# Second thought chain of a macaron layer: ring of four weight blocks, a block in every second step, outer weights read as bf16

### What is the reference?

```python
x = L0_attn_x                                     # [16, 2048, 2048] fp32
x = x + 0.5 * ffn(layernorm(x), weights)
x = x + attention(layernorm(x))                   # 16 heads, 4 kv heads, head size 128
x = x + 0.5 * ffn(layernorm(x), weights)          # the same weights again

def ffn(x, ...):
    x_norm = layer_norm(x, in_gamma, in_beta)
    thought = x_norm[:, -1, :] @ agg_w + agg_b    # last token of each sequence
    for _ in range(4):
        t = layer_norm(thought, pn_gamma, pn_beta)
        t = gelu(t @ d1_w + d1_b)                 # 2048 -> 8192
        thought = thought + (t @ d2_w + d2_b)     # 8192 -> 2048
    broadcast = (thought @ bc_w + bc_b)[:, None, :]
    gate = sigmoid(x @ gate_w + gate_b)
    return layer_norm(x + gate * broadcast, out_gamma, out_beta)
```

### What does the change do?

The ring of the second chain has four buffers, and the four first blocks are loaded in a first step of the chain that is taken at J = 8; the rest of the chain starts at J = 298. An idle step stands ahead of every block, where one stood ahead of every second block; the list has 717 steps. The outer weights (agg_w, bc_w) are copied to a bf16 tensor in DRAM by eight DMAs of GpSimd's queue during the projections, and the second chain reads all its blocks as bf16 on SyncE's queue. The tile `lsum` is dropped to make room: the logarithm is written into `rc` and inverted in place, so the wait for `v_enc` stands ahead of the logarithm.

```diff
--- before.py
+++ after.py
@@ -39,12 +39,12 @@
 
 BLOCKS = ((0, 3), (1, 3), (0, 0), (0, 1), (0, 2), (1, 0), (1, 1), (1, 2))
 TILES = (3, 0, 1, 2)
-CHAIN_FROM = 300
+CHAIN_FROM = 298
 
 
 NBLK = 8 + KSTEPS * 64 + 8
 FIRST = 72
-NW = (7, 3)
+NW = (7, 4)
 GATE_FROM = 12
 
 
@@ -60,7 +60,7 @@
 
 def cast_block(f, L):
 
-    return L < 8 or L >= NBLK - 8 or (f == 0 and L < FIRST)
+    return f == 0 and (L < FIRST or L >= NBLK - 8)
 
 
 def chain_steps():
@@ -79,6 +79,7 @@
             yield ("copy", turn)
             yield from idle
 
+    yield ("idle",)
     yield from norm("x", None)
     yield from norm("in", 0)
     for L in range(NBLK):
@@ -91,8 +92,7 @@
             yield ("turn", 5)
             yield ("copy", 5)
             yield from idle
-        if L % 2 == 0:
-            yield ("idle",)
+        yield ("idle",)
         yield ("block", L)
         if stage == "d1" and i % 8 == 7:
             yield ("gelu", ks, i // 8)
@@ -235,6 +235,7 @@
     xs2 = dint("xs2", [S, T, D], F32)
     d1bf = dint("d1bf", [32, 128, 2 * 2048], BF16)
     d2bf = dint("d2bf", [32, 128, 2 * 2048], BF16)
+    outer = dint("outer", [2, D, D], BF16)
     qd = dint("qd", [NT, 128, NH, 128], BF16)
     kd = dint("kd", [S, NKV, 128, T], BF16)
     vd = dint("vd", [S, NKV, 128, TT, HD], BF16)
@@ -254,6 +255,8 @@
 
     def block_bf16(L):
         stage, ks, i = block(L)
+        if stage in ("agg", "bc"):
+            return outer[int(stage == "bc"), i * 256:(i + 1) * 256, :].rearrange("(a p) n -> p a n", p=128)
         return (d1bf if stage == "d1" else d2bf)[i].rearrange("p (a n) -> p a n", n=2048)
 
     with ExitStack() as st:
@@ -383,7 +386,6 @@
             pP = sb3("pP", [128, 4, 1024], BF16)
             acc = sb3("acc", [128, 1024])
             accb = sb3("accb", [128, 2, 512], BF16)
-            lsum = sb3("lsum", [128, 512])
             rc = sb3("rc", [128, 512])
 
 
@@ -437,6 +439,7 @@
         a_th = sem("a_th")
         v_sg = sem("v_sg")
         d_out = sem("d_out")
+        d_outer = sem("d_outer")
         d_w4 = [sem(f"d_w4{i}") for i in range(4)]
         v_out = sem("v_out")
 
@@ -568,10 +571,12 @@
                     slot, ld, val = win_sem(f, L)
                     if L >= NW[f]:
                         wait_slot(e, f, L)
-                    if f == 0:
+                    if f == 0 and L >= FIRST:
                         wait_stored(e, 8 + (L - 8) % 64)
                     e.dma_start(t["win"][:, slot, :, :], block_bf16(L)).then_inc(ld, 16)
 
+                for L in range(NW[f]):
+                    load(L)
                 for step in STEPS:
                     if step == ("copy", 0):
                         e.wait_ge(v_tn, f * 6 + 1)
@@ -708,7 +713,7 @@
                     if J == CHAIN_FROM:
                         e.wait_ge(d_xo[0], 48)
                         load_last(1, xs2)
-                    if J >= CHAIN_FROM:
+                    if J == 8 or J >= CHAIN_FROM:
                         next(chain, None)
                 store_x(NT - 5)
                 for q in range(8):
@@ -858,6 +863,12 @@
                 e.iota(pos, pattern=[[128, TT], [0, 64]], base=0, channel_multiplier=1,
                        allow_small_or_imprecise_dtypes=True).then_inc(g_tab, 1)
 
+                def copy_outer(i):
+
+                    m, q = divmod(i, 4)
+                    rows = slice(q * 512, (q + 1) * 512)
+                    e.dma_start(outer[m, rows, :], w["bcw" if m else "aggw"][rows, :]).then_inc(d_outer, 16)
+
                 def ln_out(n):
                     sl = n % 2
                     e.wait_ge(v_u2, n + 1)
@@ -894,6 +905,9 @@
                     if n >= 2:
                         e.wait_ge(v_rope, n - 1)
                     e.tensor_tensor(rqk[:, sl, :], rqt[:, :], pw[:, :], ALU.pow).then_inc(g_rms, 1)
+                    if 4 <= n < 28 and n % 3 == 1:
+                        copy_outer((n - 4) // 3)
+                e.wait_ge(d_outer, 128)
 
             def ffn2_last():
                 def ln_in(n):
@@ -924,7 +938,7 @@
             zero_consts(1)
             e.dma_start(wbig[:, :, :], okv[:, :, :]).then_inc(d_wb, 16)
             chain = thought(1)
-            for J in range(CHAIN_FROM, NJ):
+            for J in range(CHAIN_FROM - 1, NJ):
                 next(chain, None)
             for q in range(16):
                 if q % 4 == 3:
@@ -1077,11 +1091,10 @@
                     e.wait_ge(p_sum, u + 1)
                     if u:
                         e.wait_ge(a_rc, u)
-                    e.activation(lsum[:, :], pM[u % 2][:, :], AF.Ln).then_inc(a_ls, 1)
+                        e.wait_ge(v_enc, u)
+                    e.activation(rc[:, :], pM[u % 2][:, :], AF.Ln).then_inc(a_ls, 1)
                     e.wait_ge(a_ls, u + 1)
-                    if u:
-                        e.wait_ge(v_enc, u)
-                    e.activation(rc[:, :], lsum[:, :], AF.Exp, scale=-1.0).then_inc(a_rc, 1)
+                    e.activation(rc[:, :], rc[:, :], AF.Exp, scale=-1.0).then_inc(a_rc, 1)
 
                 chain = thought(1)
                 for J in range(NJ):
@@ -1449,7 +1462,7 @@
                             project_out(u - 17)
                         if j == 6 and u:
                             normalise(u - 1)
-                        if u < NU and u * 8 + j >= CHAIN_FROM:
+                        if u < NU and (u * 8 + j == 8 or u * 8 + j >= CHAIN_FROM):
                             next(chain, None)
                 for i in range(NU - 16, NU):
                     project_out(i)
```

### Where does the old version spend its time?

How to read it: one execution, slowest core, us unless ns; L and a number is a source line. 1 busy time by engine, 2 the same in 40 slices (tenths; PEclk the granted TensorE clock), 3 DMA queues, 4 the chain that set the end, 5 groups by cost and what they waited for, 6 DMA issues and landing times.

```text
span 5303.5 us, 67912 instructions; the slowest of 8 cores (5273.5 to 5303.5 us)
## 1 busy us (share of the span) xinstructions
PE 3891.0 (73%) x20616; PEld 1593.8 (30%) x20616; DVE 2743.5 (52%) x3386; ACT 2210.6 (42%) x3206; POOL 454.9 (9%) x958
## 2 busy tenths in 40 slices
PE   0465556777523898989689877878788879678997
PEld 0122222222201444444234322222223234233343
DVE  1111111111005777776688755655556568368887
ACT  0111001111001444444799766666666669223332
POOL 1100000000001111111000000000000000013322
PEclk9977778888756999999899998999999999889998
DMA  9999998999995333332712368768796861722222
GB/s 165 226 232 233 231 227 284 337 335 334 305 257 136 128 120 127 134 126 87 155 37 84 94 217 282 275 248 286 265 334 252 302 167 64 135 104 107 108 104 96
DMA packets 210299, 1025.96 MB, mean 193 GB/s; under 512 B 17816, under 2 KB 62928, under 8 KB 116768
## 3 DMA queue, kind: packets, MB, share of 16 engines
q1 hardware_dynamic: 153376, 847.47, 45.0%
q0 software_dynamic: 51968, 140.58, 17.5%
q10 hardware_dynamic: 4608, 33.56, 1.8%
HBM read 952.40 MB, written 209.72 MB: 219 GB/s over the span
## 4 chain that ended last, share of the span: by engine, by line
PE 29%; DMA 28%; DVE 16%; another core or an unknown queue 11%; issue 6%; ACT 5%; POOL 2%; SPq 1%; POOLq 1%; DVEq 0%; ACTq 0%
DMA win<-d2bf 12%; DMA win<-d1bf 7%; PE pS L1701 6%; PE pM L1733 6%; PE pg L1601 5%; PE pO L1715 5%; DVE bst L1249 3%; DMA xs<-xa 2%; PE pA L1573 2%; ACT pP L1094 2%; PE pj L1671 2%; DMA d2bf<-win 2%; DMA win<-bcw 1%; DVE uu L1326 1%
## 5 line engine op out<-in xcount | busy, mean ns | idle before, releaser
L1094 ACT ACTIVATE pP<-pS,ebias 128x512 bf16<-128x512 f32 x2048 | 1271.3, 686 | 498.3 <-PE pS L1701 451.7
L1414 DVE TENSOR_TENSOR acc<-acc,pP 128x1024 f32<-128x1024 f32 x768 | 939.5, 1223 | 477.5 <-ACT pP L1094 445.8
L1701 PE MATMUL pS<-qr,kr 128*128 128x512 bf16 x2048 | 671.8, 393 | 143.1 <-ACT pP L1094 113.4
L1715 PE MATMUL pO<-pP,vr 128*128 128x512 bf16 x2048 | 632.8, 392 | 0.1
L1733 PE MATMUL pM<-wbig,encT 128*128 128x512 bf16 x2048 | 609.9, 390 | 19.6 <-DVE xa L1442 10.3
L1601 PE MATMUL pg<-wbig,xfm 128*128 128x512 bf16 x2048 | 587.9, 452 | 0.9 <-DVE xfm L1269 0.9
L1573 PE MATMUL pA<-win,tfm 128*32 128x512 bf16 x2304 | 204.9, 442 | 446.9 <-DMA win<-d1w 188.7
L989 ACT ACTIVATE sg<-pg 128x512 bf16<-128x512 f32 x128 | 76.3, 597 | 1016.1 <-PE pg L1603 996.9
L1573 PE MATMUL pA<-win,t2fm 128*32 128x512 bf16 x2048 | 187.0, 450 | 424.0 <-DMA win<-d2bf 284.0
L1601 PE MATMUL pg<-wbig,xf 128*128 128x512 bf16 x2048 | 485.6, 392 | 2.3 <-DVE xf L1473 2.3
L1671 PE MATMUL pj<-wbig,xf 128*128 128x512 bf16 x2048 | 452.3, 379 | 0.0
(11 more groups left out here) (159 smaller groups left out, 3673.4 us busy)
## 6 DMA issues: line engine op xcount, KB each, us to landing
win<-d1bf SPq DMA_DIRECT2D x224, 1024.0 KB, 9.9
win<-d2bf SPq DMA_DIRECT2D x224, 1024.0 KB, 11.6
xt<-x ACTq DMA_DIRECT2D x32, 1024.0 KB, 13.1
win<-d1w POOLq DMA_DIRECT2D x32, 1024.0 KB, 62.9
d1bf<-win SPq DMA_DIRECT2D x32, 1024.0 KB, 12.4
win<-d2w POOLq DMA_DIRECT2D x32, 1024.0 KB, 63.1
d2bf<-win SPq DMA_DIRECT2D x32, 1024.0 KB, 12.5
x2t<-x SPq DMA_DIRECT2D x32, 1024.0 KB, 6.1
```

The source lines that it names most:

```text
L1094: e.activation(pP[:, J % 4, i * 512:(i + 1) * 512], pS[kt % 3][:, :], AF.Exp, bias=ebias[:, 0:1], scale=1.0).then_inc(a_ex, 1)
L1414: e.tensor_tensor(acc[:, :], acc[:, :], pP[:, J % 4, :], ALU.add).then_inc(v_acc, 1)
L1701: e.matmul(pS[kt % 3][:, :], kr[:, sl, i * 128:(i + 1) * 128], qr[:, sl, :, h, :], start=True, stop=True).then_inc(p_s, 1)
L1715: q = e.matmul(pO[u % 2][:, :], vr[:, sl, kt, :], pP[:, J % 4, i * 512:(i + 1) * 512], start=(kt == 0), stop=(kt == TT - 1))
```

### How fast was the old version?

| | |
|---|---|
| median of 3 runs | 5374.93 us (5304.36 to 5418.22) |
| the profiled execution | 5304.56 us, span of its slowest core 5303.5 us |
| busy: PE / DVE / ACT / POOL | 3891.0 / 2743.5 / 2210.6 / 454.9 us |
| DMA | 1025.96 MB, mean 193 GB/s |
| chain that ended last | PE 29%, DMA 28%, DVE 16% |

### What was predicted before the run?

TensorE and its block waits were taken to bound attention beside the chain: 939 + 253 + 55 + 50 gives about 1297 us against 1494, some 200 us less. From 5375 us, with copies at 0 to 20 us, it took 5165 us, range 5090 to 5245.

### What happened to the run time?

The kernel now needs 3.7% less time.

The changed kernel takes 5120.24 us (median of four executions, 5118.43 to 5196.07); the kernel before, with a fourth execution added, takes 5345.34 us (5304.36 to 5418.22). The ratio is 0.963, with a 95% interval of 0.959 to 0.968. The ratios in this document leave out executions in which the cores of one die took over 1% longer at a lower granted clock, as in the one of 5196.07 us (0.86 against 0.89), so they are not the quotients of the medians. The profiled execution took 5119.66 us, the span of its slowest core is 5118.6 us.

What follows compares the result with a forecast made beforehand.

Steps and rivals of the forecast that it cites:

- TensorE bounds the chain's stretch, together with its waits for blocks: Attention beside the second thought chain: TensorE's work, ScalarE waits and block waits set the time, about 1297 us after the change.
- The first term: TensorE's own work in attention with the chain: 717 steps at 1.31 us, 939 us, plus 253 us for the chain.
- The chain's work hides over 137 more steps: In attention, the chain's schedule grows from 580 to 717 steps; these cost 1494 us before and about 1297 us after.
- Four buffers take away most waits for jitter: In the second chain, transfers stay tight; four buffers and earlier first loads remove most jitter waits, leaving 50 us.
- the 50 us put for the rest: TensorE's block waits in the second chain left after the change, put at 50 us, from 211 us before.
- The outer weights' 46 us nearly vanish: In the second chain, nearly all of TensorE's 46 us of waits for outer weight blocks go away.
- The copies of the outer weights to bf16 hide at 0 to 20 us: In the projection stage, copying the outer weights, 48 MB moved over 24 tiles, should hide, costing 0 to 20 us.
- The strongest way to the other side: In the chain, DMA engines limit, block waits stay whole, copies delay the projection: about 5400 us; no separate chance given.
- The time itself: Whole kernel: 5165 us from a median of 5375 us; chance 0.89 of being faster by over 2%.

### Why was the prediction right, and where its account was not?

The time fell because the attention stretch, from the first to the last score product, became 196 us shorter (1968 to 1772 us, medians over the cores), while the second thought chain ran beside it. Three parts share that: the slower pace of blocks (one in every second attention step, where two stood in three steps) 86 us (measured alone in the kernel before; 82 us when taken from the changed kernel), the bf16 outer weights with the earlier loads 48 us, the fourth buffer 62 us (measured by going back to three).

**TensorE bounds the chain's stretch, together with its waits for blocks: right.** The forecast put 1297 us for the stretch with the chain; it took 1308. Term by term: TensorE's own work was put at 939 + 253 = 1192 us and was busy for 1166; the waits for ScalarE were put at 55 and were 68; the waits for blocks were put at 50 and were 57; some 16 us are other waits. The first term rests on a misreading that cancelled out. The forecast spread the 1295 us of the old stretch over all 580 steps of the list, but only 557 attention steps lie in it (1114 score products), and 696 in the new one. With these counts the chain's own work is 1013 - 557 x 1.31 = 283 us in place of 253, attention's 696 x 1.31 = 912 us in place of 939, and the sum is nearly the same, 1195 us. The busy time came out lower because the clock rose: the granted clock of the stretch went from 0.92 to 0.96 of full speed, 2.4 GHz, as the idle times became rare, and the busy time for one score product from 0.327 to 0.320 us. Before, the first matmuls behind a block wait of 5 us or more took 1.04 to 1.05 us for a group of eight instead of 0.62. The granted clock there was 0.50, the lower level, 1.2 GHz, for example from 3577 to 3588 us around the end of a wait of 7.9 us.

**The chain's work hides over 137 more steps: right, and this is the largest part.** In the kernel before, 32 d2 blocks took 106 to 122 us at a DMA share of 0.90 to 0.95 and 314 to 330 GB/s, though TensorE was busy for only 74 to 82% of them. In the changed kernel they take 118 to 125 us, but 64 attention steps run beside them where 48 did. Sixteen steps more cost 8 us on average (113.8 to 121.5) in place of 16 x 1.45 = 23 us behind the chain. With the slower pace alone and three buffers they cost 12.5 us (126.3), which over the four stretches makes 43 of the pace's 86 us; the rest lies in the stretches of the d1 and the outer blocks. The transfers were indeed tight: a block every 3.3 us was forecast for these stretches, and one came every 3.8 us (121.5 us for 32). Two runs together show that the transfers' rate set the length of the stretches in the kernel before. With only half the bytes of each d1 and d2 block loaded, and steps, buffers and queue as they were, the four stretches fell to 87 to 100 us and the kernel to 5219.57 us. With four buffers, the bf16 outer weights and the old pace they still took 107 to 113 us at a DMA share of 0.94 to 0.95. The Trainium skill, "HBM Reference", section Specifications (TRN2), gives about 358 GB/s for each core of a pair; the 313 to 334 GB/s measured in the stretches with a DMA share of 0.89 to 0.98, with all cores running, lie a little below it.

**Four buffers take away most waits for jitter: the step that was described wrongly.** The forecast held that the slower pace would leave the transfers as tight as before, and that the ring would take away the waits. With four buffers, the bf16 outer weights and the old pace 55 waits for d1 and d2 blocks were left, 114 us in sum, where the kernel before had 93 with 165 us. The pace alone, with three buffers, cut them to 23 with 101 us. So each does a part, and the short, frequent waits answer to the pace more than to the ring. That the 50 us put for the rest came close to the 57 measured is in part luck, as the reason given for it covers only a part. The fourth buffer at the new pace took away 39 us of these waits, 22 us of them in waits of 2.7 us or more. The long waits have another cause, which the forecast did not see. Once in 32 attention steps SyncE's queue holds the load of the next x tile until the store from the same buffer has landed, in most periods 9 to 15 us, and all block loads stand behind it. The first block issued afterwards lands 7 to 9 us later, so up to 24 us pass from the start of the stand to the next block. TensorE works on from the blocks in the ring for 12 to 18 us of that with three buffers at the new pace and for about 16 us or more with four, and then waits: up to 9.2 us with three, up to 8.1 us with four. With that load issued twelve steps later in the changed kernel, no block wait was longer than 3.1 us, their sum fell from 57 to 33 us and attention from 1772 to 1739 us; a gain of the device time by it was not resolved. In the kernel before, the same move gave only 22 us of attention: there the transfers' rate bounded, and waits taken from one block appeared at another. The Trainium skill, "DMA: Bandwidth & Descriptors", section "Anatomy of one DMA — SWDGE (gpsimd) path", says that a semaphore wait happens on the issuing sequencer before dispatch. The trace agrees, here for SyncE's queue: in the changed kernel four block loads were issued within 2.4 us behind a held load, and none during the 14 us ahead of it.

**The outer weights' 46 us nearly vanish: right.** No wait for them is left in the changed kernel. **The copies of the outer weights to bf16 hide at 0 to 20 us: right**, the products of the projections took 850 to 852 us on all cores before and 850 to 860 us after.

**The strongest way to the other side was half true.** It held that the DMA engines, not the ring, are the limit, and that the time would then be about 5400 us. They were indeed the limit in part of the chain, but a limit by rate in one part of the schedule doesn't mean that the time stays: the changed schedule gives the engines that wait something to do.

**The time itself.** 5165 us was forecast and 5120 measured. The saving was sized well, 200 us against 196 us of attention. The difference lies in the start of the sum: it was taken from a median of 5375 us of three executions that spread over 114 us, while the trace that all durations came from was of an execution of 5304 us. 5304 less 200 plus the estimate for the copies is within 20 us of what was measured.

Left open: the 48 us of the outer weights and the earlier loads were not split (the waits for outer weights account for 20 us of them, 29 to 9). It is also open why the stretch ahead of the projections was some 20 us longer in all the kernels of the experiments than in the two traces of before and after. The kernel before, timed again beside them, took 5329 us at the least instead of 5304, so their edits are not the reason.

### What carries over to other kernels?

When a stream of weights runs beside a bound loop, compare the rate it asks for in its densest stretch with the rate at which the DMA engines run there; if they are at 0.9 or more of their time, another buffer shortens that stretch little (here 106 to 122 us became 107 to 113), and more steps of other work for each block can hide behind it. Buffers still pay elsewhere: the fourth was worth 62 us of attention here. Size the ring for the longest time that the issuing queue stands still, which here was a load waiting for a store to land, and for the landing of the next block behind it. Forecast from the trace's own execution where the repeats of a kernel scatter.

### What did the runs show that was not expected?

Halving the bytes of the chain's d1 and d2 blocks saved 109 us of attention, and the pace alone, which left every byte in place, 86 us: the same waits answer to several cures, so a part has to be measured alone and by taking it back. And the waits themselves seem to cost more than their length: moving the load of the x tile in the changed kernel took away 24 us of block waits and 33 us of attention. At the same work, a d2 stretch of the changed kernel had a granted clock of 0.93 to 0.94 with waits of 4 to 8 us in it and 0.97 to 0.99 when the later load had cut them to 3.1 us or less.
